# Turning each head's probabilities by DMA in four pieces instead of two

### What is the reference?

```python
scores = jnp.einsum('bhqd,bhkd->bhqk', q, k) * attn_scale
causal = jnp.tril(jnp.ones((s, s), dtype=bool))
scores = jnp.where(causal[None, None], scores, -jnp.inf)
probs = jax.nn.softmax(scores, axis=-1)
out = jnp.einsum('bhqk,bhkd->bhqd', probs, v)
out = out.transpose(0, 2, 1, 3).reshape(b, s, h * d_v)
return out @ w_proj
```

### What does the change do?

The transposes are issued for each query tile by itself, the second tile first: for heads 0 to 13 there are four (8 blocks hi, 8 lo, 4 hi, 4 lo), and for head 14 two of 8 blocks as before. Each piece signals a semaphore of its own. Whoever refills a part of a row buffer waits only for that part's turning, and the value products of each tile wait only for their own pieces.

```diff
--- before.py
+++ after.py
@@ -1207,7 +1207,7 @@
         half_min_done = sem("half_min_done")
         pt_done, p_hi_done, p_lo_done = sem("pt_done"), sem("p_hi_done"), sem("p_lo_done")
         rows_hi_done, rows_lo_done = ([sem(f"rows_{n}{i}_done") for i in range(NOWN)] for n in ("hi", "lo"))
-        hi_turned, lo_turned = ([sem(f"{n}{i}_turned") for i in range(2)] for n in ("hi", "lo"))
+        hi_turned, lo_turned = ([[sem(f"{n}{i}_turned{p}") for p in range(2)] for i in range(NOWN)] for n in ("hi", "lo"))
         pv_done, r_sum_done, o_kept, ones_set = (sem(n) for n in ("pv_done", "r_sum_done", "o_kept", "ones_set"))
         ot_done, ot_hi_done, ot_lo_done, y_done, x_added = (sem(n) for n in (
             "ot_done", "ot_hi_done", "ot_lo_done", "y_done", "x_added"))
@@ -1264,13 +1264,13 @@
             for h in range(LAST):
                 if h >= PT:
                     sp.wait_ge(pv_done, NOWN * (h - PT + 1))
-                for rows, turned, rows_done, signal in ((rows_hi, p_hi, rows_hi_done, hi_turned),
-                                                        (rows_lo, p_lo, rows_lo_done, lo_turned)):
-                    sp.wait_ge(rows_done[1], h + 1)
-                    if h < BY_PE:
-                        sp.wait_ge(rows_done[0], h + 1)
-                    n = BLOCKS if h < BY_PE else TPB
-                    sp.dma_start_transpose(turned[h % PT][:, 0:n, :], rows[:, h % 2, 0:n * P]).then_inc(signal[h % 2], 16)
+                for i in (1, 0) if h < BY_PE else (1,):
+                    blocks = slice(first_block[i], first_block[i] + len(groups_of[i]) * PER)
+                    for rows, turned, rows_done, signal in ((rows_hi, p_hi, rows_hi_done, hi_turned),
+                                                            (rows_lo, p_lo, rows_lo_done, lo_turned)):
+                        sp.wait_ge(rows_done[i], h + 1)
+                        sp.dma_start_transpose(turned[h % PT][:, blocks, :], rows[:, h % 2, columns(i)]
+                                               ).then_inc(signal[i][h % 2], 16)
             own_ffn.sync(sp)
 
         @block.gpsimd
@@ -1316,7 +1316,7 @@
 
                 pool.wait_ge(rows_hi_done[0], h + 1)
                 if h >= 2:
-                    pool.wait_ge(lo_turned[h % 2], turns(h - 2))
+                    pool.wait_ge(lo_turned[0][h % 2], turns(h - 2))
                 nc.gpsimd.tensor_tensor(rows_lo[:, h % 2, columns(0)], probs[:, h % 2, columns(0)],
                                         rows_hi[:, h % 2, columns(0)], ALU.subtract).then_inc(rows_lo_done[0], 1)
 
@@ -1408,7 +1408,7 @@
 
                 dve.wait_ge(rows_hi_done[1], h + 1)
                 if h >= 2:
-                    dve.wait_ge(lo_turned[h % 2], turns(h - 2))
+                    dve.wait_ge(lo_turned[1][h % 2], turns(h - 2))
                 elif h == 0:
                     dve.wait_ge(absorbed.m_products, absorbed.NG - 1)
                 nc.vector.tensor_tensor(rows_lo[:, h % 2, columns(1)], s_b[1][h % 2].rearrange("p a n -> p (a n)"),
@@ -1569,7 +1569,7 @@
                 if h == 0:
                     act.wait_ge(absorbed.m_products, absorbed.NG - 1)
                 if h >= 2:
-                    act.wait_ge(hi_turned[h % 2], turns(h - 2))
+                    act.wait_ge(hi_turned[i][h % 2], turns(h - 2))
                 src = s_b[1][h % 2].rearrange("p a n -> p (a n)") if i == 1 else probs[:, h % 2, columns(0)]
                 nc.scalar.activation(rows_hi[:, h % 2, columns(i)], src, ACT.Copy).then_inc(rows_hi_done[i], 1)
 
@@ -1715,9 +1715,9 @@
                     pe.wait_ge(absorbed.m_kept, 2 * absorbed.NG)
                     pe.wait_ge(ones_set, 1)
                 last = len(groups_of[i]) * PER - 1
-                if i == 1 and h < LAST:
-                    pe.wait_ge(hi_turned[h % 2], turns(h))
-                    pe.wait_ge(lo_turned[h % 2], turns(h))
+                if h < (LAST if i == 1 else BY_PE):
+                    pe.wait_ge(hi_turned[i][h % 2], turns(h))
+                    pe.wait_ge(lo_turned[i][h % 2], turns(h))
                 for k in range(last + 1):
                     if k % PER == 0 and (h == LAST or i == 0 and h >= BY_PE):
                         pe.wait_ge(p_lo_done, counted(h, groups_of[i][k // PER]))
```

### What does the profiler show before the change?

One profiled execution on the slowest core, in us unless ns is written; L12 is line 12 of the kernel. 1 busy time (PEld: TensorE's weight loads), 2 busy tenths in 40 slices (PEclk: granted clock), 3 DMA queues, 4 the chain that ended last, 5 costly groups with the idle time before them and its releaser, 6 DMA issues.

```text
span 219.9 us, 4714 instructions; the slowest of 8 cores (217.1 to 219.9 us)
## 1 busy us (share of the span) xinstructions
PE 206.3 (94%) x1736; PEld 177.6 (81%) x1736; DVE 150.6 (68%) x395; ACT 126.8 (58%) x238; POOL 97.0 (44%) x155
## 2 busy tenths in 40 slices
PE   6999999798999999999999998899989999989894
PEld 6899977596889888888777687788878986889893
DVE  2684313896578465657879879898878999854453
ACT  2447556536334333344376599989879997722351
POOL 4337199661020000900456858797869872002000
PEclk9999999999999999999999999999999999999999
DMA  5988596003992000000000019999999999900001
GB/s 132 267 228 192 114 231 144 5 0 82 283 316 84 0 3 0 0 1 3 1 0 0 3 36 154 194 258 108 257 139 255 152 211 262 99 3 1 0 3 48
DMA packets 69144, 23.47 MB, mean 107 GB/s; under 512 B 58752, under 2 KB 69120, under 8 KB 69120
## 3 DMA queue, kind: packets, MB, share of 16 engines
q1 hardware_dynamic: 69120, 23.16, 53.3%
HBM read 11.36 MB, written 0.26 MB: 53 GB/s over the span
## 4 chain that ended last, share of the span: by engine, by line
PE 30%; DMA 9%; DVE 5%; ACT 4%; issue 2%; SPq 1%; POOL 0%; POOLq 0%; DVEq 0%
DMA b_p_lo<-wide 9%; PE pair L1692 6%; PE one L1726 5%; PE pair L1113 4%; PE pair L1793 3%; PE pair L1643 2%; PE one L1122 2%; PE pair L1677 2%; PE one L775 2%; PE pair L789 1%; PE one L1692 1%; SPq L1273 1%; ACT wide L1574 1%; ACT pair L1556 1%; PE pair L1632 1%
## 5 line engine op out<-in xcount | busy, mean ns | idle before, releaser
L1692 PE MATMUL pair<-b_kq 128*128 128x512 f32 x120 | 32.4, 406 | 1.8 <-DVE wide L1414 1.3
L165 POOL TENSOR_TENSOR ln_var_eps<-ln_mv,eps 128x1 f32<-128x1 f32 (+3 forms) x13 | 2.6, 199 | 61.9 <-DVE ln_mv L158 61.8
L1692 PEld LDWEIGHTS pair<-b_kq 128*128 128x128 f32 x120 | 21.1, 189 | 6.5 <-issue 2.1
L1320 POOL TENSOR_TENSOR wide<-wide 128x512 f16<-128x512 f32 x14 | 16.2, 1161 | 9.3 <-ACT wide L1574 4.7
L1414 DVE TENSOR_TENSOR wide<-pair,wide 128x1024 f16<-128x1024 f32 x15 | 18.3, 1222 | 2.5 <-DMA b_p_lo<-wide 2.4
L1556 ACT ACTIVATE pair<-pair,b_neg_max 128x1024 f32<-128x1024 f32 x15 | 16.3, 1087 | 3.7 <-DVE b_neg_max L1396 3.6
L947 ACT ACTIVATE f_gate<-pair,gate_s 128x512 f32<-128x512 f32 (+1 forms) x12 | 8.3, 688 | 16.8 <-PE pair L984 16.8
L984 PE MATMUL pair<-f_xt_hi,gu_hi 128*128 128x512 f32 x44 | 17.6, 400 | 0.3 <-ACT f_xt_hi L940 0.3
L984 PE MATMUL pair<-f_xt_hi,gu_lo 128*128 128x512 f32 x44 | 17.4, 396 | 0.0
L1726 PE MATMUL one<-b_v,b_p_hi 128*128 128x65 f16 (+1 forms) x288 | 14.8, 193 | 1.7 <-DMA b_p_lo<-wide 1.7
L1574 ACT ACTIVATE wide<-pair 128x1024 f16<-128x1024 f32 x15 | 15.4, 1024 | 1.7 <-DMA ln_xn<-wide 0.8
(11 more groups left out here) (231 smaller groups left out, 617.4 us busy)
## 6 DMA issues: line engine op xcount, KB each, us to landing
wide<-in_w_proj SPq DMA_DIRECT2D x1, 2048.0 KB, 10.4
wide<-in_w_dq_nope_t SPq DMA_DIRECT2D x1, 1152.0 KB, 6.7
x_res<-in_x SPq DMA_DIRECT2D x3, 256.0 KB, 6.4
wide<-in_w_dq_nope_t SPq DMA_DIRECT2D x2, 384.0 KB, 7.9
wide<-in_gate_t SPq DMA_DIRECT2D x2, 320.0 KB, 5.9
wide<-in_up_t SPq DMA_DIRECT2D x2, 320.0 KB, 4.5
wide<-in_down_t SPq DMA_DIRECT2D x1, 640.0 KB, 5.7
w_dk<-in_w_dk_nope_t SPq DMA_DIRECT2D x1, 512.0 KB, 8.1
```

Of the source, the lines that this page charges most:

```text
L1320: nc.gpsimd.tensor_tensor(rows_lo[:, h % 2, columns(0)], probs[:, h % 2, columns(0)], rows_hi[:, h % 2, columns(0)], ALU.subtract).then_in ...
L1692: mm = nc.tensor.matmul(s_b[i][h % 2][:, a, :], q[:, h % 2, own], keys[:, a * CH:(a + 1) * CH], start=(n == 0), stop=(n == len(terms) - 1))
```

### What were the times without the change?

| | before |
|---|---|
| median time | 222.16 us (2 runs, 221.4 to 222.92) |
| the profiled execution's own time | 221.66 us |
| its span on the slowest core | 219.9 us (cores 217.1 to 219.9) |
| TensorE busy | 206.3 us (94%) |
| VectorE busy | 150.6 us (68%) |
| ScalarE busy | 126.8 us (58%) |
| GpSimd busy | 97.0 us (44%) |
| share of the chain of waits: TensorE, DMA, VectorE, ScalarE | 30%, 9%, 5%, 4% |
| largest DMA link of the chain | b_p_lo<-wide, 9% |

### What was predicted before the run?

SyncE's issue queue was to set the pace: 73.5 us against 58.9 us, growth 14.6 us, less about 1, 1.5 and up to 3 us, leaves about 9 us, so 222.2 becomes 231 us, range 223 to 239 us.

### What happened to the run time?

Run time went up by 12.6%.

The changed kernel took 250.0 us (median of 11 runs, 248.78 to 251.16) against 221.75 us for the kernel before in the same measurement (10 runs): a ratio of 1.126, 95% interval 1.122 to 1.130. It is 28 us slower. The profiled execution has a span of 248.4 us on its slowest core, 28.5 us more than the 219.9 us of before.

What follows compares the result with a forecast made beforehand.

Steps and rivals of the forecast that it cites:

- TensorE's waits before: TensorE, 130 to 190 us: 1.7 us of waits for turned probabilities and 1.3 us for VectorE; an earlier landing returns at most about 3 us.
- most of an issue is a fixed price: SyncE's queue: twelve blocks take 1.41 to 1.52 us, eight 1.34 and 1.22 us; a third fewer blocks saves about 0.2 us.
- the queue would set the pace: SyncE's queue: some 4.9 us a head against 4.1 us; row buffers hold two heads, so refilling engines wait for a turning.
- the sum of the queue: SyncE's queue after: 30 eight-block and 28 four-block issues, 38.4 + 29.4 us, plus 5.7 us of gaps: 73.5 us.
- 5.5 of the 14.6 us of growth would be given back: Off the queue's 14.6 us growth: about 1 us earlier start, 1.5 us slack, up to 3 us folded waits; about 9 stay.
- The price of a four-block piece: SyncE's queue: about 1.05 us estimated for each issue of four blocks, beside 1.28 us for eight.
- The gaps, put at 0.1 us: SyncE's queue, between issues: 57 gaps of about 0.1 us, 5.7 us in all.
- an earlier first piece: Start of SyncE's queue: the first piece goes earlier, taking about 1 us off the growth.
- 1.5 us of slack: Before the last turned head's products, which start at 192.24 us: 1.5 us of slack comes off the growth.
- waits folded into issues: SyncE's queue: waits inside today's issues (2.90 us against 1.41 us) partly vanish, taking up to 3 us off the growth.
- The rival named beside the forecast: SyncE's queue: issue priced by blocks, four blocks 0.5 us, 3 us a head kept, 219.5 us; no chance of its own given.

### Why was the prediction wrong?

**The main cause.** SyncE's queue pays for each transposing DMA and hardly for its size. A piece of four blocks took 1.26 us of the queue, one of eight 1.26 to 1.31 us and a whole one of twelve mostly 1.41 to 1.56 us. The change raises the DMAs of a core from 30 to 58, so the queue's stretch, from its first issue to the end of its last, grows from 58.9 to 87.3 us, 28.4 us of the 28.5 us by which the span grew. The kernel before with two DMAs of one block more a head, read by nobody, took 250.64 us against 219.94 us; with the change's order and signals but 29 DMAs it took 222.92 us; with 58 pieces and the old signals 246.84 us.

**What held.** That TensorE's waits before (1.7 us for turned probabilities) left little to win, that most of an issue is a fixed price, and that the queue would set the pace from then on through the two row buffers. The direction was right.

**The step that failed: the sum of the queue.** The forecast was 231 us, a growth of 9 us; it came to 28. It was said that the queue would need 73.5 us in place of 58.9 us, and that 5.5 of the 14.6 us of growth would be given back. Three things were wrong in it, and they add up to the 19.3 us that were missing:

- The price of a four-block piece was extrapolated to 1.05 us from twelve and eight blocks; it is 1.26 us. By the medians the 58 issues take 23 x 1.264 + 23 x 1.307 + 12 x 1.268 = 74.3 us, with 57 gaps of 0.05 us 77.2 us: 3.7 us over the forecast. The gaps, put at 0.1 us, hid a part of the error.
- Bare issues after were set against the whole stretch before. Of the 58.9 us only some 46 us were bare issues and their gaps (28 of twelve blocks and two of eight: 28 x 1.45 + 1.34 + 1.22, and 29 x 0.1), and 12.8 us were waits and stretched issues. Bare against bare the queue's time grows from 46.1 to 77.2 us, by 31.1 us. The rest falls only from 12.8 to 87.3 - 77.2 = 10.1 us, and the forecast had nothing for these 10.1 us. This is the largest term. Nearly all of it lies in seven issues of 1.87 to 3.95 us, which are 9.5 us longer than seven of 1.27 us.
- The 5.5 us given back did not come. About 1 us was to come from an earlier first piece; it started at 129.80 us on the slowest core, against 129.96 us before. Then 1.5 us of slack was to lie before the products of head 14, the last that is turned by DMA. There was none to use up: before, its last piece was issued at 187.60 us and landed 4.5 us later, 0.1 us before the products at 192.24 us. After, it was issued at 215.80 us and landed 2.9 us later, and now 1.4 us passed before the products at 220.14 us. (The queue's view of that one piece, kernel before and kernel after, and TensorE's first product of head 14 after.)

```profile
L1273 SPq DMA_TRANSPOSE b_p_lo<-wide x1: 1218/1218/1218, 187.6 to 187.6; - x1
...
DMA to landing us min/median/max: 4.5/4.5/4.5
```

```profile
L1272 SPq DMA_TRANSPOSE b_p_lo<-wide x1: 1307/1307/1307, 215.8 to 215.8; - x1
...
DMA to landing us min/median/max: 2.9/2.9/2.9
```

```profile
220.14 0.32 PE L1726 MATMUL one<-b_v,b_p_hi 128*128 128x65 f16 x2
```

TensorE came late to them: it had first waited for head 13's last piece and then transposed the attention's outputs of the earlier heads (L1803) (chain of waits of the kernel after: start, us, what):

```profile
210.45 5.06 DMA b_p_lo<-wide
215.51 0.14 issue
215.65 0.81 PE one L1726 x12
216.46 0.91 PE one L1707 x4
217.36 2.99 PE pair L1803 x14
220.35 1.74 PE one L1726 x36
```

From the end of the last issue to the end of the span it took 31.1 us before and takes 31.3 us after. Last, up to 3 us were to come from waits folded into issues, read from an issue of 2.90 us before. No wait of the queue ended inside that issue; it is one of the stretched ones, and the kernel after has those too. Some waits did shrink, the 2.7 us between 12.8 and 10.1 us, but they were never in the 73.5 us, so they could not be taken off it.

**The rival named beside the forecast**, an issue priced by its blocks (219.5 us), is refuted by the rows: in the kernel with two small DMAs more a head, a twelfth of the blocks costs five sixths of the price (1.19 against 1.44 us).

The Trainium skill, page "Perfetto Trace Analysis", section "What "DMA-bound" means", names an issuing engine's track that is solid DMA slices as a bound of its own, where the window is the generation of descriptors and not the moving of data. The trace agrees that this was the bound (gaps of 0.05 us in the queue, a DMA share of 0.72). Only a small part of that window goes with the blocks here: from one block to twelve it grows by about a quarter of a microsecond. The Trainium skill, page "DMA: Bandwidth & Descriptors", section "Rules for kernel authors", advises to coalesce many small transfers into one. Here hi and lo joined in one DMA are worth 27 us against the change (222.92 against 250.0 us), for the queue's sake.

### What carries over to other kernels?

Price a split of transposing DMAs by their number first: here each held the issuing queue about 1.2 us from one block up. Before splitting, set the queue's bare issue time a stage against the stage's period (some 3.1 us of 4.1 us a head before, 5.3 us after), and keep the stretched issues of the old queue in the sum of the new one, as they did not vanish here when the queue became the bound. If finer release is wanted, lay out the data so that the finer pieces need no more DMAs; here, where TensorE waited only 1.7 us in all for them, even that won nothing.

### What did the hardware show besides?

**Stretched issues beside instruction fetches.** Some issues last far longer than 1.3 us. In two of the seven of the kernel after a wait ended, which may be a part of it (135.15 and 194.29 us); in the other five none did. Each of the seven has a packet of the two instruction queues, q8 and q14, within about a microsecond of it. The longest are at 166.18 (3.49 us) and 210.45 (3.95 us), each with two packets. The reverse does not hold: an issue at 187.60 us with such a packet beside it took 1.26 us. The DMA view of 166 to 170 us of the kernel after, 40 slices of 0.1 us:

```profile
GB/s 294 289 289 287 294 277 290 10 82 0 0 0 0 36 177 251 253 256 192 33 0 0 0 0 0 0 0 8 18 8 0 10 26 26 18 5 15 10 10 18
...
q8 instruction: 1, 0.02, 4.0%
q14 instruction: 1, 0.01, 3.1%
```

The transposes fall from 290 GB/s to nothing, come back, and fall away again for 2 us. The kernel before has it too: at 150 us, with two such packets, the issue of 149.82 us took 3.81 us and the DMA moved 48 GB/s from 150 to 153.6 us; of that issue up to 1.5 us was a wait for TensorE. The two coincide; no run here took a fetch away, so that the one causes the other is not shown.

**TensorE's clock.** With TensorE waiting, the granted clock fell. After a stretch with no product from 212 to 215 us it was at 0.50 (1.2 GHz) up to 221 us, and with TensorE at work it was back at 1.00 (2.4 GHz) from 222 us (windows of the kernel after, columns as above):

```profile
212.00:213.00 1.00, 0.00 (x0) 0.00 (x0) 0.00 (x0) 0.00 (x0) 0.00 (x0) 1.00 0.11 24
...
215.00:216.00 1.00, 0.35 (x8) 0.39 (x9) 0.00 (x0) 0.00 (x0) 0.00 (x0) 0.50 0.30 67
216.00:217.00 1.00, 1.00 (x13) 0.96 (x10) 0.47 (x3) 0.00 (x0) 0.00 (x0) 0.50 0.88 195
```

The fourteen transposes of L1803 took 3.19 us there (421 ns each), against 1.75 us (273 ns) for the same fourteen before. It is one part of the rise of TensorE's busy time (206.3 to 214.5 us), but little of the loss, as the stretch behind the last issue grew by only 0.2 us.
